# A conditioned block's tail: one k step of the first down layer ahead of the scales, and the last chunk's ReLU and up tiles in halves

## The edit

It has two parts. In the tail's beginning, `down_layer_first(0, TA)` is cut: its k step 0 (one float32 matmul) goes ahead of `spread_scales`, the other three stay; each k step now waits for its own copied slice. For the last chunk alone, the two ReLU writes are made in column halves (both forms of the first half, then both of the second), `down_lower` follows half by half, and the up tiles go in the order high 0, high 1, low 0, low 1, high 2, low 2, high 3, low 3, where they went all high, then all low.

```diff
+        def relu_pieces(c):
+            return [slice(0, CH // 2), slice(CH // 2, CH)] if is_last(c) else [slice(0, CH)]
...
-                for half in (down_hi, down_f32):
-                    act.activation(half[:, par, :], x1_bank[0][:, :], ACT.Relu, bias=bdc[:, 0:1]).then_inc(relu_done, 1)
+                for cols in relu_pieces(c):
+                    for half in (down_hi, down_f32):
+                        act.activation(half[:, par, cols], x1_bank[0][:, cols], ACT.Relu, bias=bdc[:, 0:1]).then_inc(relu_done, 1)
...
             def down_lower(c, par):
-                dve.wait_ge(relu_done, 2 * (c - 1) + 2)
-                dve.tensor_tensor(down_lo[:, par, :], down_f32[:, par, :], down_hi[:, par, :], ALU.subtract).then_inc(down_split, 1)
+                for i, cols in enumerate(relu_pieces(c)):
+                    dve.wait_ge(relu_done, 2 * (c - 1) + 2 * i + 2)
+                    dve.tensor_tensor(down_lo[:, par, cols], down_f32[:, par, cols], down_hi[:, par, cols], ALU.subtract).then_inc(down_split, 1)
...
-            def down_layer_first(c, bank):
+            def down_layer_first(c, bank, slices=range(KD)):
                 pe.wait_ge(layers_ready, 2)
-                pe.wait_ge(x1T_done, KD * (c + 1))
-                for k in range(KD):
+                for k in slices:
+                    pe.wait_ge(x1T_done, KD * c + k + 1)
                     mm = pe.matmul(bank[:, :], wd_first[:, k * BN:(k + 1) * BN], x1T[:, c, k, :], start=(k == 0), stop=(k == KD - 1))
-                mm.then_inc(down_full, 1)
+                    if k == KD - 1:
+                        mm.then_inc(down_full, 1)
...
+                pe.wait_ge(relu_done, 2 * (c - 1) + 1)
+                if is_last(c):
+                    high(0)
+                    high(1)
+                    pe.wait_ge(down_split, c - 1)
+                    low(0)
+                    low(1)
+                    pe.wait_ge(relu_done, 2 * (c - 1) + 3)
+                    high(2)
+                    pe.wait_ge(down_split, c)
+                    low(2)
+                    high(3)
+                    low(3)
+                else:
+                    for t in range(TT):
+                        high(t)
+                    pe.wait_ge(down_split, c - 1)
+                    for t in range(TT):
+                        low(t)
...
             turn_x1_first(1, (0, 1))
+            down_layer_first(0, TA, (0,))
             spread_scales(NCH - 1)
             turn_x1_first(1, (2, 3))
-            down_layer_first(0, TA)
+            down_layer_first(0, TA, (1, 2, 3))
             down_layer_first(1, HY)
```

More of the change, by code:

```diff
@@ L1207, in up_layer, with high @@
             def up_layer(c, b, par):
-                pe.wait_ge(relu_done, 2 * (c - 1) + 1)
-                for t in range(TT):
+                def high(t):
                     rows = slice(t * P, (t + 1) * P)
@@ L1213, in up_layer, with low @@
                     pe.matmul(up_bank[t][:, :], down_hi[:, par, rows], wu_lo[:, :, b, :], start=False, stop=False)
-                pe.wait_ge(down_split, c - 1)
-                for t in range(TT):
+                def low(t):
                     rows = slice(t * P, (t + 1) * P)
                     pe.matmul(up_bank[t][:, :], down_lo[:, par, rows], wu_hi[:, b - 1, :], start=False, stop=True).then_inc(up_full, 1)
+                pe.wait_ge(relu_done, 2 * (c - 1) + 1)
[17 more added lines that the diff above has]
+                        low(t)
             turn_x1_first(0)
```

## The program it belongs to

```python
def L0(x, cond, norm_w, up_w, down_w):
    scale = cond @ norm_w.T + 1.0
    h = x * (scale[:, None, :] * rsqrt(mean(x * x) + EPS))
    val, gate = split(h @ up_w.T, 2, axis=-1)
    h = val * gelu(gate)
    return act_quant(h) @ weight_quant(down_w).T + x      # act_quant: by 127 / the row's max |h|

def L1(x, h_lang, Wd, bd, Wu, bu, Wdd, bdd, Wdu, bdu):
    dWd = ((h_lang @ Wdd.T + bdd) * 0.1).reshape(B, BN, D)
    dWu = ((h_lang @ Wdu.T + bdu) * 0.1).reshape(B, D, BN)
    down = relu(einsum('bld,bnd->bln', x, Wd + dWd) + bd)
    return x + einsum('bln,bdn->bld', down, Wu + dWu) + bu
```

## Where the time went without the edit

| | |
|---|---|
| time, median of 3 runs | 964.22 us (964.22 to 965.14) |
| profiled execution: time / span | 964.68 / 962.8 us |
| granted TensorE clock, mean | 0.995 |
| PE busy | 945.7 us (98%) |
| DVE / ACT busy | 690.6 / 435.6 us |
| chain that ended last, by engine | PE 95%, DVE 2%, ACT 1%, issue 1%, DMA 1% |
| tail, from the last up product to the end | 878.2 to 962.8 us |
| last quantised tile of the tail (ACT, L649) | begins at 897.03 us, takes 0.63 |
| down products of the tail (PE, L1066) | begin at 891.18 us, 64 in 13.98 us |
| last chunk's stores (256 KB each) | four, issued from 958.23 on; median 2.2 us from issue to landing |

### Its profile

How to read it: one execution, slowest core, us unless ns; L and a number is a source line. 1 busy time by engine, 2 the same in 40 slices (tenths; PEclk the granted TensorE clock), 3 DMA queues, 4 the chain that set the end, 5 groups by cost and what they waited for, 6 DMA issues and landing times.

```text
span 962.8 us, 13718 instructions
## 1 busy us (share of the span) xinstructions
PE 945.7 (98%) x5296; PEld 467.1 (49%) x5296; DVE 690.6 (72%) x1095; ACT 435.6 (45%) x801; POOL 52.7 (5%) x52
## 2 busy tenths in 40 slices
PE   7999999999999999999999999999999999999997
PEld 5555544444444444444444444444444444445585
DVE  5869887875877677866877587866977675256665
ACT  4878757322751257322752156312742256214343
POOL 1000000000000000000000000000000000000564
PEclk9999999999999999999999999999999999999999
DMA  9446543464435642564536743574436641320584
GB/s 331 150 137 165 174 160 99 142 183 124 153 122 154 175 132 98 151 177 122 164 110 164 168 146 92 154 182 118 148 112 182 167 138 55 94 77 23 183 298 175
DMA packets 103770, 141.95 MB, mean 147 GB/s; under 512 B 35732, under 2 KB 41368, under 8 KB 103192
## 3 DMA queue, kind: packets, MB, share of 16 engines
q1 hardware_dynamic: 103704, 141.06, 48.6%
HBM read 112.72 MB, written 20.97 MB: 139 GB/s over the span
## 4 chain that ended last, share of the span: by engine, by line
PE 95%; DVE 2%; ACT 1%; issue 1%; DMA 1%; SPq 0%; DVEq 0%; ACTq 0%
PE bank L1003 23%; PE bank L1004 22%; PE bank L1005 22%; PE bank L1056 10%; PE bank L1015 6%; PE bank L1066 1%; PE bank L980 1%; PE bank L1181 1%; PE bank L1173 1%; PE bank L1212 1%; PE bank L1202 1%; PE bank L1204 1%; PE bank L1213 1%; PE bank L1203 1%; PE bank L1194 1%
## 5 line engine op out<-in xcount | busy, mean ns | idle before, releaser
L1003 PE MATMUL bank<-x_split,w_hi 128*128 128x512 f16 x1024 | 389.4, 380 | 2.3 <-DVE x_split L706 2.3
L1004 PE MATMUL bank<-x_split,w_hi 128*128 128x512 f16 x1024 | 389.0, 380 | 0.0
L1005 PE MATMUL bank<-x_split,w_lo 128*128 128x512 f16 x1024 | 388.8, 380 | 0.0
L754 DVE STREAM_TRANSPOSE delta_reg<-delta_reg 128x512 f32<-128x512 f32 x256 | 261.2, 1111 | 13.1 <-PE bank L1015 13.1
L576 ACT ACTIVATE g<-h 128x512 f32<-128x512 f32 x128 | 80.7, 630 | 272.5 <-DVE h L851 272.5
L851 DVE SCALAR_TENSOR_TENSOR h<-bank,desc,g 128x512 f32<-128x512 f32 x128 | 94.7, 740 | 106.1 <-issue 78.2
L1003 PEld LDWEIGHTS bank<-x_split,w_hi 128*128 128x128 f16 x1024 | 100.5, 98 | 128.0 <-issue 10.6
L565 ACT ACTIVATE g<-bank,desc 128x512 f32<-128x512 f32 x128 | 87.6, 685 | 164.1 <-PE bank L1005 163.9
L1005 PEld LDWEIGHTS bank<-x_split,w_lo 128*128 128x128 f16 x1024 | 100.4, 98 | 121.4 <-issue 1.1
L1004 PEld LDWEIGHTS bank<-x_split,w_hi 128*128 128x128 f16 x1024 | 100.3, 98 | 112.6 <-issue 0.8
L1056 PE MATMUL bank<-wqT,qreg 128*128 128x512 fp8e4 x448 | 101.3, 379 | 0.0
(11 more groups left out here) (164 smaller groups left out, 622.3 us busy)
## 6 DMA issues: line engine op xcount, KB each, us to landing
delta_reg<-in_L_cond_Wdd SPq DMA_DIRECT2D x64, 512.0 KB, 3.7
delta_reg<-in_L_cond_Wdu SPq DMA_DIRECT2D x64, 512.0 KB, 3.7
qreg<-in_L_cond_up_w SPq DMA_DIRECT2D x32, 256.0 KB, 4.4
xr<-in_x SPq DMA_DIRECT2D x30, 256.0 KB, 4.0
x_scratch<-xr SPq DMA_DIRECT2D x30, 256.0 KB, 4.5
xn<-in_x SPq DMA_DIRECT2D x7, 1024.0 KB, 6.3
h<-in_L_cond_down_w SPq DMA_DIRECT2D x4, 1024.0 KB, 7.8
qreg<-in_L_cond_down_w SPq DMA_DIRECT2D x16, 256.0 KB, 3.7
```

The source lines that it names most:

```text
L754: last = dve.transpose(natT[:, t, kk, :, :].rearrange("p a (r e) -> p e a r", e=4), nat[:, u % NAT, kk, :])
L1003: pe.matmul(bank[:, :], w_hi[:, k, cols], xh[:, par, k, :], start=(k == 0), stop=False)
L1004: pe.matmul(bank[:, :], w_hi[:, k, cols], xl[:, par, k, :], start=False, stop=False)
L1005: mm = pe.matmul(bank[:, :], w_lo[:, k, cols], xh[:, par, k, :], start=False, stop=(k == KD - 1))
```

## Measured

About level: a run takes 0.19% less time than it did.

The changed kernel took 962.91 us (median of 22 runs, 961.65 to 964.62) beside 964.54 us for the kernel before on the same chips (22 runs, 963.76 to 966.24). The ratio is 0.9981, with a 95% interval of 0.9975 to 0.9988: faster by 0.19%, or about 1.8 us (1.2 to 2.4); the medians themselves differ by 1.63 us. The profiled execution of after took 962.96 us, with a span of 961.2 us at a mean granted clock of 0.998. Against the earlier trace rows stand these lines of its timeline, in the same columns; the code's lines have moved by three to six.

A forecast was written before the change was run, and what follows sets the result against it. TensorE was taken to set the tail's pace nearly everywhere, with a ScalarE, TensorE, VectorE and stores chain ending it. Gains of 0.5 + 0.9 = 1.4 us from 964.22 gave 962.8 us, range 962.0 to 964.1.

The forecast's parts named there:

- both terms: In the tail: 0.5 us from TensorE's later work coming forward, and 0.9 us from the last chunk's sums starting earlier.
- The k step fills the idle time, worth about 0.5 us: Tail's beginning: one k step of about 0.88 us fills TensorE's 0.53 us wait; later work comes forward about 0.5 us.
- The late scales cost nothing: Tail's beginning: scales go out about 0.3 us later, free because over 5 us of slack remain before the quantised products.
- The sums start 0.9 us earlier: Last chunk: tile 0 ready near 956.4, sums start at about 956.6 instead of 957.51, 0.9 us earlier.
- VectorE's term: Last chunk: four half ReLUs, about 1.75 us, and a half subtraction end at about 956.6, where the sums then start.
- The stores follow the sums: End of the last chunk: the stores follow the sums and so end 0.9 us earlier.

The follow-up runs named there:

- the second part alone: Changed kernel with k step 0 back behind the scales, ReLU halves and new tile order kept: 963.86 us beside 964.87 for before, ratio 0.9988.

## Looking back

### Why the prediction was right in its mechanism, near in its time partly by luck, and short in both terms

The prediction said 962.8 us, no change beyond 0.2%, from two gains of 0.5 and 0.9 us in the tail. Measured were 962.91 us and a ratio of 0.9981 (0.9975 to 0.9988), just inside 0.2%. By the stretches of the traces the gains were 0.74 and 1.14 us, each 0.24 more than predicted. That the time came within 0.1 us is partly luck: the gain was larger than the 1.4 us of the sum, and the kernel before measured 964.54 us where the prediction started from 964.22. So is the side of the 0.2% on which the ratio fell, as its interval reaches 0.25%.

**The main cause.** The kernel is faster because one float32 k step now runs where TensorE waited for the scales, 0.74 us, and because the last chunk's first sum starts 2.00 us after its ReLU instead of 3.14, 1.14 us. Of the 1.14 us, 0.22 come from TensorE's earlier start (0.52 us after the ReLU's start, where it was 0.74), and the rest from four high matmuls at 0.23 us that no longer stand ahead of tile 0. With the k step put back behind the scales, and the last chunk as changed, the first stretch (tail's first transposes to first down product) returned to the 12.75 us of before, the second stayed at 2.00, and the time was 0.9988 of before's (0.9979 to 0.9997). That interval overlaps the whole change's, so the split between the parts rests on the stretches; they repeated: the first was 12.75 us in both profiled executions with the k step behind the scales and 12.01 or 12.02 in all four with it ahead.

**"The k step fills the idle time, worth about 0.5 us": right mechanism, mis-sized.** I took the idle time from TensorE's bracket, 0.53 us. That bracket counts from the modelled end of the last transpose (881.39+1.04 = 882.43), but TensorE can start the next instruction sooner: in the changed kernel the k step began 0.87 us after those transposes began, not 1.04. The room was 882.96-881.39-0.87 = 0.70 us. The trace of before had this spacing too: behind the next eight transposes, which began at 883.44, the float32 layer began at 884.32, 0.88 us later. The Trainium skill, page "Perfetto Trace Analysis", section "Tensor Engine Instruction (MATMUL, LD_WEIGHTS)", says that a TensorE instruction's end is computed from its size and not observed. This trace is in keeping with that, as the k step began 0.17 us before the end shown for the transposes. The k step takes 0.86 us, so the scales went out 0.16 late (4.69 us into the tail against 4.53), not 0.3 late. So 0.86-0.16 = 0.70 us is won in this way, and the rest of the 0.74 lies between the spread's start and the float32 layer's (1.31 us against 1.36); its cause was not looked for.

**"The late scales cost nothing": right.** The prediction took over 5 us of slack from the first quantised tile alone. With all four k steps ahead of them, the scales went out another 2.58 us later, and the stretch to the first down product (12.02 us) and the down products' length (13.36 us against 13.37) did not move. The first quantised tile was then ready at 887.94, still 1.85 us ahead of the first down product (889.79), and the last at 899.71, while the down products ran on to 903.77.

**"The sums start 0.9 us earlier": right mechanism, VectorE's term mis-sized.** The prediction put tile 0 of TensorE at 2.03 us after the ReLU's start and named VectorE's second half difference as the limit, at 2.23; measured were 2.00. I took 0.5 us for a half ReLU and about 1.75 for four; a half is 0.47 us long, but the next starts some 0.36 us after its start, and four end 955.44-953.88 = 1.56 us after the first began. That is 0.29 more than the 1.27 of two whole ones, so small instructions do cost something, but less than was allowed. The Trainium skill, page "VectorE: DVE Perf Modes", section "The TRN2 errata — SBUF-src ops pay a fixed extra latency per instruction", has a row for ScalarE from PSUM, 172 cycles and one for each column at 1.2 GHz; my estimate from it is 0.57 us for 512 columns and 0.36 for 256. The spacings of this trace agree within 0.02 us, 0.59 and 0.36, and the records, 0.69 and 0.47, are longer. The chain of waits leads the first sum back to TensorE's tile 0.

```profile
953.88 0.48 ACT down_hi L645
954.36 0.04 issue
954.40 0.50 PE bank L1217
954.91 0.24 PE bank L1218
955.15 0.23 PE bank L1217
955.38 0.23 PE bank L1218
955.62 0.24 PE bank L1222
955.86 0.02 issue
955.88 0.03 DVE h L947
```

The columns are start, duration and what the chain passed through: a half ReLU, four high matmuls and one low one, where before there were eight high ones. The half difference ends at 955.48+0.42 = 955.90 beside it, 0.02 us after the sum's start. VectorE was probably free a little sooner: behind another operation of 0.42 us in this trace, at 885.81, its next one began 0.33 us after that start. The sum began 0.43 us after the first low matmul (955.45), and 0.42 in the kernel before. So TensorE's tile 0, and not VectorE, most likely sets the sums now; no run moved the difference alone to show it.

**What the prediction did not see: the order and the halves help each other.** Tile order alone, with a whole ReLU, gave a first sum at 2.58 us (0.56 won), since TensorE then waited for VectorE's whole difference. Halves alone, in the old order, gave 2.93 (0.21 won). Together they gave 2.00 (1.14 won).

**"The stores follow the sums": right.** From the first sum to the end of the span it was 5.29 us before and 5.32 after, and the four stores were issued over 2.12 and 2.13 us. The four sums took 2.48 us in both, so TensorE kept ahead of VectorE with the last tiles.

### What to carry to other kernels

When work is to fill a wait of TensorE, read the room from start to start: the bracket before a matmul leaves out the pipelined end of the one before, here 0.17 of 0.70 us. When the last tiles are taken one by one, cut their producers to the same size; the order alone gave half of what order and halves gave together (0.56 of 1.14 us). For effects of 1 us in 960, compare stretches between landmarks of the trace, and not the span: over six executions the one from the first down product to the last ReLU, which no variant changed, was 63.18 to 63.23 us, while the tail's start moved by 2.0.

### What I had not expected of the hardware

The beginning of the kernel varies more than this change is worth. Busy times of the stretches 0 to 50, 50 to 100 and 100 to 860 us follow, each row ending with granted clock, DMA share and GB/s; first the kernel before:

```profile
0.00:50.00 50.00, 43.71 (x245) 28.26 (x246) 35.18 (x111) 34.08 (x78) 4.29 (x14) 0.97 0.67 234
50.00:100.00 50.00, 47.70 (x263) 26.43 (x262) 40.99 (x114) 40.66 (x84) 0.00 (x0) 0.97 0.51 152
100.00:860.00 760.00, 758.62 (x4329) 350.69 (x4328) 547.76 (x757) 322.24 (x572) 8.27 (x6) 1.00 0.48 139
```

Then the run with the second part alone, up to 100 us:

```profile
0.00:50.00 50.00, 43.11 (x248) 27.38 (x249) 35.85 (x113) 34.99 (x79) 4.29 (x14) 1.00 0.68 236
50.00:100.00 50.00, 47.03 (x271) 25.70 (x270) 40.87 (x114) 40.52 (x84) 0.00 (x0) 1.00 0.52 157
```

Where the granted clock was 1.00 in both early stretches the tail began at 877.15 (and 877.77 with four k steps ahead); where it was 0.97 in one or both, at 878.43 to 879.16. Behind 100 us the clock is 1.00 in both. Code that no variant touches thus moved the tail by up to 2.0 us, which is why the second part alone had the shorter span, 960.4 us, than the whole change, 961.2, while its median ratio was the worse. One place of it can be read in the timelines: after the same wait of TensorE, first in the kernel before and then with the second part alone.

```profile
69.74 1.97 PE L980 MATMUL bank<-identf,qreg 128*128 128x128 f32 x8 [2.30 <-DVE qreg L688]
```

```profile
68.90 1.09 PE L985 MATMUL bank<-identf,qreg 128*128 128x128 f32 x8 [2.30 <-DVE qreg L692]
```

From 70 to 72 us the granted clock was 0.50 in the first, the lower of the two levels (1.2 and 2.4 GHz), and 1.00 in the second. From the start of these transposes to the fourth matmul of the next product it was 3.24 us (to 72.98) against 1.71 (to 70.61), or 1.53 us lost. From 62 to 75 us the clock was 0.87 in four of the six profiled executions and 1.00 in two. What decides between the two was not tried.

The spans of the executions fall in two groups too. Of 19 of the kernel before, 9 at a mean clock of 0.998 to 1.000 lasted 961.5 to 962.5 us, and 10 at 0.995 lasted 963.0 to 964.2. Against these, the medians with the second part alone are shorter by 1.0 us in the group of the higher clock and by 0.95 in that of the lower, beside 1.14 in its stretch. Those of the whole change, measured at another time, are shorter by 1.35 and 1.5 us, beside 1.88 in its stretches: inside the interval of 1.2 to 2.4 us, but the missing 0.4 to 0.5 us is not explained.
